# First attention's weighted sum: head by head in four column tiles, both key groups in one bank

## The chip, the cores and the metric

The kernel runs on one core of a Trainium2 chip. The metric is the device time of one execution in microseconds (us); the time before is the median of three runs, 3813.15 us, from 3805.92 to 3814.63 us. A measurement of this kernel can tell a change from none when it is over about 0.2%.

## What is computed

The program is two transformer layers over 32 batches of 56 tokens, each with a cross attention and a feed-forward part. The change touches only the first layer's cross attention. Cut to what matters, for each batch:

```python
q = _ln((x @ Wq + bq).reshape(b, s1, H, HD), qn_w, qn_b)        # 56 tokens, 16 heads of 16
k, v   = keys and values of 1484 context rows                    # main key group
k_dca, v_dca = keys and values of the last 16 context rows       # second key group
ctx     = softmax(q k^T * SCALE) @ v
ctx_dca = softmax(q k_dca^T * SCALE) @ v_dca
ctx = ctx + DCA_WEIGHT * ctx_dca                                  # DCA_WEIGHT = 1
return ctx @ Wo + bo
```

Each softmax is over its own key group, so the two results are divided by their own sums before they are added.

## The kernel before, in words

Each engine runs its own instruction list, and semaphores order them. `layer0_attention` loops over pairs of batches: the first pair is unrolled, 14 pairs are a hardware loop, the last pair is unrolled again. A batch has 12 slots, one for each chunk of 124 main keys. In slot j TensorE computes the scores of chunk j (`scores`, `scored`, L749), ScalarE takes their exponential into `probs` (L928), and one slot later TensorE multiplies the exponentials by the values (`values`, which calls `weighted`, L741) into one PSUM bank, `O`, where the sum over chunks builds up. Scores may not be computed before ScalarE has read the scores of two chunks earlier, and ScalarE may not overwrite `probs` before the weighted sum of two chunks earlier is done.

Between these, the slots carry small units. `SLOTS0` gives for each slot the units that run before and after its weighted sum. Some of them belong to the batch itself: SD (scores of the second key group), PD (its weighted sum), ODT (its result turned), and OT, C, Y (the previous batch's result turned, turned again and projected). The others prepare the next batch: T (rows turned), K0, V0, K1, V1 (keys and their norm, in two halves), W0, W1, WD (values), M0 to M7 (largest score of each pair of heads) and R (the shift row). All units share three PSUM banks in turn (`Ring`): a piece may be written when the piece three places earlier has been read by ScalarE or VectorE. VectorE normalises the keys after slots 3 and 5, SyncE then copies them by DMA into `key_stack` (L709 for the high halves, L713 for the low halves), and M4 to M7 wait for the second half's copies. The next batch's scores need its shift row, which VectorE writes at the end of the batch (L1029).

The weighted sum before takes heads in pairs, eight float32 matmuls for each chunk. A matmul has the values and a column of ones of both heads (34 columns) as weights and the exponentials of both heads (112 columns) as the moving side, so it also computes each head's values with the other head's exponentials. Pairs alternate between two column tiles of the array, output partitions 0 to 33 and 64 to 97. In the trace each float32 matmul is two weight loads and two matmul records. After the last chunk VectorE copies the bank (two copies, L949), TensorE turns it (OT, four transposes, L809), and VectorE takes reciprocals, sets the unwanted cross terms to zero with `col_parity` (L963), multiplies (L967) and adds. The second key group does all of this by itself, with a bank of the ring, its own copies, transposes (ODT) and divisions; its result is added in `att_half` (L1016).

Of the kernel before, what the change touches and what calls it, by code (L numbers as in the profile page):

```python
# [59 lines left out]
PW = 2 * VW  # L60
PSPAN = 64 + PW

# [134 lines left out]
def make_persistent(k):  # L197
# [30 lines left out]
    with ExitStack() as s:  # L228
        k.probs = [k.sbuf(s, f"probs{i}", [P, 2, HALF]) for i in range(2)]
        with ExitStack() as s1:  # L230
            k.heads_n = k.sbuf(s1, "heads_n", [P, QT, DC])
            k.heads_t = k.sbuf(s1, "heads_t", [DC, HEADS, 2, SEQ])
        with ExitStack() as s0:
            k.values_a = k.sbuf(s0, "values_a", [CH0, CHUNKS, HPAIRS * PW])
            k.rows_raw = k.sbuf(s0, "rows_raw", [CH0, CHUNKS, DC])
            k.sums_t = k.sbuf(s0, "sums_t", [P, HALF])
            k.sums_dt = k.sbuf(s0, "sums_dt", [P, HALF])
# [114 lines left out]
def layer0_memory(k, s):  # L352
# [9 lines left out]
    k.col_parity = sb("col_parity", [TT, 2])  # L362
# [23 lines left out]
    k.values = [k.values_a, sb("values_b", [CH0, CHUNKS, HPAIRS * PW])]  # L386
# [3 lines left out]
    k.values_d = [sb(f"values_d{i}", [DCA, HPAIRS * PW]) for i in range(2)]  # L390
# [5 lines left out]
    k.rsum, k.rpar, k.rsum_d, k.rpar_d = (sb(n, [TT, HPAIRS, 2]) for n in ("rsum", "rpar", "rsum_d", "rpar_d"))  # L396
    k.parts, k.parts_d = (sb(n, [TT, HPAIRS, 2, HD0]) for n in ("parts", "parts_d"))
    k.att_d, k.att_half, k.att = (sb(n, [TT, HPAIRS, HD0]) for n in ("att_d", "att_half", "att"))
# [4 lines left out]
def setup(k):  # L403
# [10 lines left out]
    with nc.Block() as block:  # L414
# [23 lines left out]
        def _(g):  # L438
# [3 lines left out]
            g.memset(k.col_parity[:, :], 1.0).then_inc(pool_own, 1)  # L442
            g.memset(k.rep16[:, :], 0.0).then_inc(pool_own, 1)
            g.wait_ge(pool_own, 5)
# [4 lines left out]
            blocks = ((heads, HD0, [[-HD0, 8], [0, HD0]]), (k.row_parity3[:, :, :], HD0, [[-2 * HD0, 3], [-HD0, 2]]),  # L449
                      (k.col_parity[:, :], SEQ, [[-SEQ, 2]]))  # L450
# [6 lines left out]
            g.wait_ge(pool_own, 10)  # L457
# [8 lines left out]
            g.wait_ge(pool_own, 17)  # L466
# [26 lines left out]
        def _(v):  # L493
# [14 lines left out]
            v.wait_ge(pool_own, 17)  # L508
# [38 lines left out]
        def _(pe):  # L547
            pe.wait_ge(pool_own, 17)
# [34 lines left out]
        def _(a):  # L583
# [6 lines left out]
            a.wait_ge(pool_own, 17)  # L590
# [41 lines left out]
def pieces0(unit):  # L632

    if unit in ("PD", "OT", "ODT", "Y"):
        return 1, "v"
# [24 lines left out]
def layer0_attention(k):  # L660
    nc, i = k.nc, k.i
    (full, free_a, free_v, s_full, shift_done, exp_done, pv_done, rstd, khat, keys_fin, hi_done, lo_done, q_ready, dup_rows, row_ready,
     o_read, rs_own, rsd_own, att_ready, resid_done, loaded, consts) = k.sems(*("a0_" + n for n in (
         "shared_full", "shared_free_a", "shared_free_v", "scores_full", "shift_done", "exp_done", "pv_done", "rstd", "khat", "keys_fin", "hi_done",
         "lo_done", "q_ready", "dup_rows", "row_ready", "o_read", "rs_own", "rsd_own", "att_ready", "resid_done",
# [6 lines left out]
    CONSTS = 8  # L672
# [12 lines left out]
    def pair_block(bank, m):  # L685

        at = 64 * (m % 2)
        return k.bank(bank, (at, at + PW), TT, (m // 2) * TT)

    with nc.Block() as block:  # L690
# [45 lines left out]
        def _(pe):  # L736
            def weighted(bank, values, probs, n, start, stop):

                flat = probs[0:n, :, :].rearrange("p h c -> p (h c)")
                for m in range(HPAIRS):  # L740
                    last = pe.matmul(pair_block(bank, m), values[:, m * PW:(m + 1) * PW],  # L741
                                     flat[:, m * TT:(m + 1) * TT], start=start and m < 2, stop=stop,
                                     skip_group_check=True)
                return last
# [9 lines left out]
            def piece(part, pair, key, batch):  # L754
# [44 lines left out]
                elif name == "PD":  # L799
                    pe.wait_ge(free_a, ring.was_read(part, pair, (odd, "SD", 1)))  # L800
                    last = weighted(at, k.values_d[odd], k.probs_d, DCA, True, True)
                elif name in ("OT", "ODT"):
                    src = k.sums_t if name == "OT" else k.sums_dt
                    if name == "OT":
                        pe.wait_ge(o_read, batch)
                    else:
                        pe.wait_ge(free_v, ring.was_read(part, pair, (odd, "PD", 0)))
                    for n in range(HPAIRS // 2):
                        last = pe.transpose(k.bank(at, (0, TT), PSPAN, n * P), src[0:PSPAN, n * TT:(n + 1) * TT],  # L809
# [30 lines left out]
            def values(batch, odd, j):  # L840

                pe.wait_ge(exp_done, CHUNKS * batch + j + 1)
                if j == 0:
                    pe.wait_ge(dup_rows, batch + 1)
                    at_least(pe, o_read, batch)
                weighted(O, k.values[odd][:, j, :], k.probs[j % 2], CH0, j == 0, j == CHUNKS - 1
                         ).then_inc(pv_done, 1)
# [97 lines left out]
        def _(v):  # L945
            def copy_sums(dst, bank):

                for at in (0, 64):
                    last = v.tensor_copy(dst[at:at + PW, :], k.bank(bank, (at, at + PW), HALF))  # L949
                return last  # L950
# [5 lines left out]
            def divided(at, read, count, own, rsum, rpar, parts):  # L956


                tiles = k.bank(at, (0, TT), BANK).rearrange("p (m c) -> p m c", c=64)[:, :, 0:PW].rearrange(
                    "p m (e s) -> p m e s", s=VW)  # L960
                v.reciprocal(rsum[:, :, :], tiles[:, :, :, HD0]).then_inc(own, 1)
                v.wait_ge(own, 3 * count + 1)
                v.tensor_tensor(rpar[:, :, :], rsum[:, :, :],  # L963
                                k.col_parity[:, :].unsqueeze(1).to_broadcast([TT, HPAIRS, 2]), ALU.mult
                                ).then_inc(own, 1)
                v.wait_ge(own, 3 * count + 2)
                v.tensor_tensor(parts[:, :, :, :], tiles[:, :, :, 0:HD0],  # L967
                                rpar[:, :, :].unsqueeze(3).to_broadcast([TT, HPAIRS, 2, HD0]), ALU.mult
                                ).then_inc(free_v, 1)
                v.wait_ge(free_v, read)  # L970
# [29 lines left out]
            def piece(part, pair, odd, name, b, batch):  # L1000
# [3 lines left out]
                if name == "PD":  # L1004
                    last = copy_sums(k.sums_dt, at)
                elif name == "ODT":
                    divided(at, read, batch, rsd_own, k.rsum_d, k.rpar_d, k.parts_d)
                    v.tensor_tensor(k.att_d[:, :, :], k.parts_d[:, :, 0, :], k.parts_d[:, :, 1, :], ALU.add
                                    ).then_inc(rsd_own, 1)
                    return  # L1010
                elif name == "OT":
                    prev = batch - 1
                    at_least(v, att_ready, prev)
                    divided(at, read, prev, rs_own, k.rsum, k.rpar, k.parts)
                    v.wait_ge(rsd_own, 3 * prev + 3)
                    v.tensor_tensor(k.att_half[:, :, :], k.parts[:, :, 0, :], k.att_d[:, :, :], ALU.add  # L1016
                                    ).then_inc(rs_own, 1)
# [1531 lines left out]
```

## Time and profile before

| what | us |
|---|---|
| median of three runs | 3813.15 |
| the profiled execution | 3814.59 |
| its span (first to last instruction) | 3812.8 |
| first attention in it, about | 175 to 1838 |
| TensorE matmuls busy in the span | 3186.0 (84%) |
| VectorE busy | 2479.0 (65%) |
| ScalarE busy | 2062.5 (54%) |

The profile is one execution. The profiled execution's time is its span and 1.8 us around it. A busy time counts when at least one instruction of the engine ran; matmuls overlap each other, so a busy TensorE can still have room. The granted clock is the share of 2.4 GHz that TensorE got: 1.0 is 2.4 GHz, 0.5 is 1.2 GHz.

### The profile page before, as it was taken

What the parts mean: (1) busy time and instruction counts of PE and PEld (TensorE: products, weight loads), DVE (VectorE), ACT (ScalarE), POOL (GpSimd) and SP (SyncE); (2) the same over time, 40 slices, a digit from 0 to 9 for tenths busy, and PEclk for the clock granted to TensorE, in tenths of its full rate; (3) what the DMA queues carried; (4) which work ended last, traced back from release to release, by engine and by line L of the source; (5) the groups of instructions that cost most, each with busy time, mean ns of one, the idle gap of its engine ahead of it and who ended that gap; (6) DMA issues with size and microseconds to landing.
All of it is one profiled execution on the core that took longest, in us unless ns stands there. A gap on an engine that the chain in (4) does not pass through costs nothing. (4 is left out here: it accounts for less than half of the span.)

```text
span 3812.8 us, 76231 instructions
## 1 busy us (share of the span) xinstructions
PE 3186.0 (84%) x27634; PEld 2266.9 (59%) x27634; DVE 2479.0 (65%) x3680; ACT 2062.5 (54%) x2759; POOL 989.0 (26%) x611
## 2 busy tenths in 40 slices
PE   3698998888888988889543889999999999999756
PEld 1365665556565665555422467777777777777556
DVE  6366666665566666666688667777777777777411
ACT  2365665566555665556313366666666666666411
POOL 5000000000000000000324055555555555555311
PEclk9699999999999999999766899999999999999878
DMA  1222222222222222222200321111111111110124
GB/s 48 64 64 62 67 54 56 61 65 63 50 62 60 67 64 51 61 59 59 79 0 16 133 99 46 42 42 55 50 42 42 42 46 53 47 42 34 64 88 141
DMA packets 137978, 223.06 MB, mean 59 GB/s; under 512 B 22391, under 2 KB 98968, under 8 KB 136505
## 3 DMA queue, kind: packets, MB, share of 16 engines
q1 hardware_dynamic: 135257, 215.00, 19.7%
q0 software_dynamic: 2528, 5.12, 0.4%
q8 instruction: 166, 2.72, 0.3%
q14 instruction: 27, 0.22, 0.0%
HBM read 119.59 MB, written 22.21 MB: 37 GB/s over the span
## 5 line engine op out<-in xcount | busy, mean ns | idle before, releaser
L2170 POOL TENSOR_TENSOR probs_lo<-probs,probs_hi 125x896 f16<-125x896 f32 x384 | 733.9, 1911 | 742.4 <-ACT probs_hi L2004 742.4
L1998 ACT ACTIVATE probs<-shifted,mask_bias 125x896 f32<-125x896 f32 x384 | 400.1, 1042 | 489.3 <-DVE shifted L2045 484.4
L928 ACT ACTIVATE probs<-psum 124x896 f32<-124x896 f32 x384 | 354.5, 923 | 559.9 <-PE psum L749 559.9
L1026 DVE TENSOR_REDUCE maxima<-psum 112x1 f32<-112x496 f32 (+1 forms) x1024 | 473.1, 538 | 59.2 <-PE psum L790 59.2
L1905 PE MATMUL psum<-rows_hi,probs_hi 125*128 125x129 f16 x2688 | 479.1, 221 | 18.1 <-POOL probs_lo L2170 11.3
L2092 DVE CUSTOM_DVE_ANT_0 masked<-psum,bias_row 128x1500 bf16<-128x1500 f32 x224 | 385.3, 1720 | 142.4 <-PE psum L1862 132.0
L1909 PE MATMUL psum<-rows_hi,probs_lo 125*128 125x129 f16 x2688 | 477.8, 221 | 0.0
L1907 PE MATMUL psum<-rows_lo,probs_hi 125*128 125x128 f16 x2688 | 477.0, 220 | 0.0
L2045 DVE TENSOR_TENSOR shifted<-psum,shift 125x896 f32<-125x896 f32 x384 | 417.4, 1087 | 60.8 <-PE psum L1890 60.4
L2004 ACT ACTIVATE probs_hi<-shifted,mask_bias 125x896 f16<-125x896 f32 x384 | 394.3, 1027 | 0.0
L1890 PE MATMUL psum<-q_hi,ctx_hi 128*125 128x448 f16 x768 | 279.9, 364 | 44.6 <-DVE shifted L2045 33.6
L790 PE MATMUL psum<-key_stack,q_diag 96*112 96x496 f16 (+1 forms) x768 | 270.6, 407 | 53.6 <-DVE maxima L1026 41.0
L749 PE MATMUL psum<-q_diag,key_stack 128*124 128x112 f16 (+1 forms) x3328 | 269.1, 227 | 43.3 <-issue 38.1
L749 PEld LDWEIGHTS psum<-q_diag,key_stack 128*124 128x124 f16 (+1 forms) x3328 | 243.9, 138 | 99.8 <-issue 80.7
L1905 PEld LDWEIGHTS psum<-rows_hi,probs_hi 125*128 125x128 f16 x2688 | 263.2, 98 | 66.9 <-POOL probs_lo L2170 29.5
L1907 PEld LDWEIGHTS psum<-rows_lo,probs_hi 125*128 125x128 f16 x2688 | 264.3, 98 | 20.1 <-issue 0.2
L1890 PE MATMUL psum<-q_lo,ctx_hi 128*125 128x448 f16 x768 | 271.0, 353 | 0.0
L1890 PE MATMUL psum<-q_hi,ctx_lo 128*125 128x448 f16 x768 | 271.0, 353 | 0.0
L1909 PEld LDWEIGHTS psum<-rows_hi,probs_lo 125*128 125x128 f16 x2688 | 263.2, 98 | 0.0
L975 DVE TENSOR_TENSOR kc<-kc,krs 128x1536 f32<-128x1536 f32 x64 | 112.4, 1757 | 220.5 <-ACT krs L918 220.5
L775 PE MATMUL psum<-ksq,same_head 128*128 128x512 f32 x384 | 185.0, 618 | 43.7 <-ACT ksq L900 43.7
L1092 POOL TENSOR_TENSOR q_diag<-q_stack,row_parity 96x896 f16<-96x896 f32 (+1 forms) x32 | 53.6, 1676 | 594.1 <-PE psum L749 593.9
(378 smaller groups left out, 5799.6 us busy)
## 6 DMA issues: line engine op xcount, KB each, us to landing
key_stack<-key_hi SPq DMA_DIRECT2D x512, 96.0 KB, 2.1
key_stack<-key_lo SPq DMA_DIRECT2D x256, 96.0 KB, 2.1
rows<-in_ctx_dram SPq DMA_DIRECT2D x32, 750.0 KB
bias_row<-bias_scratch SPq DMA_DIRECT2D x32, 750.0 KB, 4.0
rows_raw<-in_ctx_dram SPq DMA_DIRECT2D x96, 248.0 KB
w<-in_L_ffn_w_dram SPq DMA_DIRECT2D x16, 1024.0 KB, 8.0
q_hi_scratch<-q_stage_hi SPq DMA_DIRECT2D x4, 1792.0 KB, 5.7
q_lo_scratch<-q_stage_lo SPq DMA_DIRECT2D x4, 1792.0 KB, 9.6
```

Source lines behind the costliest of these rows:

```text
L749: last = pe.matmul(dst[:, (m % 4) * TT:(m % 4 + 1) * TT], k.key_stack[odd][:, m, b, cols], k.q_diag[odd][:, m, :, :], start=True, stop=True)
L928: a.activation(k.probs[j % 2][0:CH0, :, :], scores_bank(j, (0, CH0)), ACT.Exp, scale=SCALE0 / (UP * UP)).then_inc(exp_done, 1)
L1026: last = v.tensor_reduce(k.maxima[:, m, c:c + 1], k.bank(at, (0, TT), hi - lo, lo), AX.X, ALU.max)
L1890: last = pe.matmul(dst, ctx, q[odd][:, h * HALF:(h + 1) * HALF], start=(n == 0), stop=(n == 2))
L1905: pe.matmul(dst[:, t // 3, at:at + DC + 1], p_hi, rows_hi, start=(j == 0 and t % 3 == 0), stop=False, skip_group_check=True)
L1907: pe.matmul(dst[:, t // 3, at:at + DC], p_hi, rows_lo, start=False, stop=False, skip_group_check=True)
L1909: last = pe.matmul(dst[:, t // 3, at:at + DC + 1], p_lo, rows_hi, start=False, stop=(j == CHUNKS - 1), skip_group_check=True)
L1998: a.activation(k.probs[j % 2][0:CH1, :, :].rearrange("p h c -> p (h c)"), src, ACT.Exp, bias=bias, scale=SCALE1 / (UP * UP)).then_inc(p_do ...
L2004: a.activation(k.probs_hi[j % 3][:, :], src, ACT.Exp, bias=bias, scale=SCALE1 / (UP * UP)).then_inc(hi_done, 1)
L2045: v.tensor_tensor(k.shifted[j % 2][:, :, :], k.banks(S, 2, (0, CH1), HALF), k.shift1[odd][0:CH1, :].rearrange("p (h c) -> p h c", h=2), AL ...
L2092: v.tensor_tensor_reduce(k.masked[:, :, :], shared(3, (0, P), SPAN1), k.bias_row[:, :, :], 1.0, -3e38, ALU.add, ALU.max, k.max_f[:, m:m + ...
L2170: g.tensor_tensor(k.probs_lo[j % 3][:, :], k.probs[j % 2][0:CH1, :, :].rearrange("p h c -> p (h c)"), k.probs_hi[j % 3][:, :], ALU.subtrac ...
```

## The change

The weighted sum is taken head by head. One matmul has one head's values and ones (17 columns) as weights and that head's exponentials (56 columns) as the moving side; there are 16 for each chunk instead of 8, in four column tiles that start at output partitions 0, 32, 64 and 96. Cross terms are no longer computed. The main key group uses columns 0 to 223 of bank `O` and the second key group columns 224 to 447 of the same bank, so PD and ODT are gone from the slots and from the ring. The second group's weighted sum (`values_dca`) comes in slot 1, behind the main group's first one. At the batch's end VectorE reads the bank in one copy of 113 partitions (before: two of 34, and two more for the second group), OT turns four blocks of 113 by 112 (before: 98 by 112, and four more in ODT), and one reciprocal, one multiplication and one addition finish both groups. The multiplications by `col_parity`, `att_half`, and the three instructions that made `col_parity` are gone. One matmul of zeros over the whole bank is added ahead of the loop, since the copy also reads partitions that no head writes.

```diff
-SLOTS0 = {0: (["SD"], ["T"]), 1: (["PD"], ["OT"]), 2: (["K0"], ["ODT"]), 3: (["V0"], ["K1"]),
+SLOTS0 = {0: (["SD"], ["T"]), 1: ([], ["OT"]), 2: (["K0"], []), 3: (["V0"], ["K1"]),
...
+def head_at(r, g):
+    return 2 * (4 * (r // 2) + g) + r % 2
...
-    def pair_block(bank, m):
-        at = 64 * (m % 2)
-        return k.bank(bank, (at, at + PW), TT, (m // 2) * TT)
+    def head_block(r, g, at):
+        return k.bank(O, (32 * g, 32 * g + VW), SEQ, at + r * SEQ)
...
-            def weighted(bank, values, probs, n, start, stop):
+            def weighted(values, probs, n, at, start, stop):
                 flat = probs[0:n, :, :].rearrange("p h c -> p (h c)")
-                for m in range(HPAIRS):
-                    last = pe.matmul(pair_block(bank, m), values[:, m * PW:(m + 1) * PW],
-                                     flat[:, m * TT:(m + 1) * TT], start=start and m < 2, stop=stop,
-                                     skip_group_check=True)
+                for r in range(4):
+                    for g in range(4):
+                        h = head_at(r, g)
+                        last = pe.matmul(head_block(r, g, at), values[:, h * VW:(h + 1) * VW],
+                                         flat[:, h * SEQ:(h + 1) * SEQ], start=start and r == 0, stop=stop,
+                                         skip_group_check=True)
                 return last
...
-                elif name == "PD":
-                    pe.wait_ge(free_a, ring.was_read(part, pair, (odd, "SD", 1)))
-                    last = weighted(at, k.values_d[odd], k.probs_d, DCA, True, True)
-                elif name in ("OT", "ODT"):
...
+                elif name == "OT":
+                    pe.wait_ge(o_read, batch)
+                    for n in range(4):
+                        last = pe.transpose(k.bank(at, (0, TT), PSPAN, n * P), k.sums_t[0:PSPAN, n * TT:(n + 1) * TT],
                                             k.ident[0:PSPAN, 0:PSPAN])
...
+            def values_dca(part, pair, odd):
+                wait_alone(k, pe, free_a, ring.was_read(part, pair, (odd, "SD", 1)))
+                weighted(k.values_d[odd], k.probs_d, DCA, HALF // 2, False, True)
...
                             values(batch - 1, 1 - odd, CHUNKS - 1)
+                        if j == 1:
+                            values_dca(part, pair, odd)
...
             pe.wait_ge(consts, CONSTS)
+            pe.matmul(k.bank(O, (0, P), HALF), k.sums_t[:, 0:P], k.sums_t[:, :], start=True, stop=True)
...
-                copy_sums(k.sums_t, O).then_inc(o_read, 1)
+                v.tensor_copy(k.sums_t[0:PSPAN, :], k.bank(O, (0, PSPAN), HALF)).then_inc(o_read, 1)
...
+                    tiles = k.bank(at, (0, TT), BANK).rearrange("p (s m c) -> p s m c", s=2, c=32)
+                    v.reciprocal(k.rsum[:, :, :], tiles[:, :, :, HD0]).then_inc(rs_own, 1)
+                    v.wait_ge(rs_own, prev + 1)
+                    v.tensor_tensor(k.parts[:, :, :, :], tiles[:, :, :, 0:HD0],
+                                    k.rsum[:, :, :].unsqueeze(3).to_broadcast([TT, 2, HPAIRS, HD0]), ALU.mult
+                                    ).then_inc(free_v, 1)
+                    v.wait_ge(free_v, read)
+                    v.tensor_tensor(k.att[:, :, :], k.parts[:, 0, :, :], k.parts[:, 1, :, :], ALU.add
                                     ).then_inc(att_ready, 1)
```

## Rows read from the trace of the kernel before

**Rows 1.** Stretches: length, each engine's busy us, TensorE's clock, DMA share, GB/s; first attention
```profile
175.00:1838.00 1663.00, 1488.13 (x13373) 998.87 (x13372) 1047.30 (x1870) 988.50 (x1528) 67.06 (x61) 0.97 0.25 59
```

**Rows 2.** The same view from one shift row's end (L1029) to the next
```profile
860.13:911.32 51.19, 45.75 (x420) 30.57 (x420) 33.28 (x59) 31.46 (x49) 2.22 (x2) 1.00 0.26 62
911.32:966.48 55.16, 48.47 (x420) 32.67 (x422) 34.04 (x62) 31.68 (x49) 2.22 (x2) 0.96 0.24 59
966.48:1018.49 52.01, 47.10 (x428) 31.48 (x424) 33.30 (x59) 31.46 (x49) 2.22 (x2) 0.98 0.25 61
1392.48:1443.04 50.56, 45.76 (x420) 30.57 (x420) 33.29 (x59) 31.46 (x49) 2.22 (x2) 1.00 0.26 63
```

**Rows 3.** Timeline, first slots of a batch: start, us, engine, line, count [idle before <-releaser]
```profile
861.39 0.96 PE L741 MATMUL psum<-probs,values_a 124*34 124x112 f32 x16
862.29 1.49 PE L763 MATMUL psum<-ident,rows_raw 124*128 124x124 f32 x12
...
864.45 0.96 PE L741 MATMUL psum<-probs_d,values_d 16*34 16x112 f32 x16
...
865.34 0.96 PE L741 MATMUL psum<-probs,values_b 124*34 124x112 f32 x16
...
866.23 0.55 PE L809 MATMUL psum<-ident,sums_t 98*112 98x98 f32 x4
...
867.27 0.92 ACT L928 ACTIVATE probs<-psum 124x896 f32<-124x896 f32 x1 [1.79 <-PE psum L749]
...
868.16 0.68 ACT L900 ACTIVATE kc<-psum,bias_c 128x496 f32<-128x496 f32 x1
...
870.74 0.55 PE L809 MATMUL psum<-ident,sums_dt 98*112 98x98 f32 x4
...
872.12 2.84 PE L775 MATMUL psum<-ksq,same_head 128*128 128x512 f32 x6 [0.38 <-ACT ksq L900]
```

**Rows 4.** Timeline, middle of the same batch, SyncE's DMA queue among the engines
```profile
895.61 2.42 SPq L713 DMA_DIRECT2D key_stack<-key_lo  x4
...
901.49 0.83 PE L790 MATMUL psum<-key_stack,q_diag 96*112 96x496 f16 x3 [1.64 <-DVE maxima L1026]
901.91 7.41 DVE L1026 TENSOR_REDUCE maxima<-psum 112x1 f32<-112x496 f32 x16 [1.15 <-PE psum L790]
```

**Rows 5.** Line 713 in that batch: from issue to landing
```profile
DMA to landing us min/median/max: 2.1/2.2/4.0
```

**Rows 6.** Timeline of 20 ns, from 902.24, and of another 20 ns, from 902.36
```profile
902.25 0.29 PE L741 MATMUL psum<-probs,values_b 124*34 124x112 f32 x2
...
902.25 0.39 PE L741 MATMUL psum<-probs,values_b 124*34 124x112 f32 x4
```

**Rows 7.** Line 775 in that batch: shortest, median, longest ns, first and last start
```profile
L775 PE MATMUL psum<-ksq,same_head x12: 592/592/692, 872.1 to 883.3; 128*128 128x512 f32 x12
```

**Rows 8.** Timeline where the pair loop goes back to its start
```profile
1017.42 0.96 PE L741 MATMUL psum<-probs,values_b 124*34 124x112 f32 x16
...
1021.38 1.94 PE L749 MATMUL psum<-q_diag,key_stack 128*124 128x112 f16 x16 [3.00 <-issue]
...
1023.25 1.71 PE L741 MATMUL psum<-probs,values_b 124*34 124x112 f32 x16
```

**Rows 9.** Timeline of the last batch and of what follows it
```profile
1828.97 0.96 PE L741 MATMUL psum<-probs,values_b 124*34 124x112 f32 x16
1829.08 0.92 ACT L928 ACTIVATE probs<-psum 124x896 f32<-124x896 f32 x1 [0.56 <-PE psum L749]
...
1830.45 0.96 PE L741 MATMUL psum<-probs,values_b 124*34 124x112 f32 x16
...
1835.50 1.26 DVE L949 COPY sums_t<-psum 34x448 f32<-34x448 f32 x2 [13.13 <-PE psum L741]
...
1837.75 0.17 DVE L963 TENSOR_TENSOR rpar<-rsum,col_parity 112x16 f32<-112x16 f32 x1
...
1838.42 0.29 DVE L1016 TENSOR_TENSOR att_half<-parts,att_d 112x128 f32<-112x128 f32 x1
```

More of the change, by code:

```diff
@@ L59 @@
 VW = HD0 + 1
-PW = 2 * VW
-PSPAN = 64 + PW
+PSPAN = 96 + VW
 class Turns:
@@ L389, in layer0_memory @@
     k.krs = sb("krs", [P, 3, BANK])
-    k.values_d = [sb(f"values_d{i}", [DCA, HPAIRS * PW]) for i in range(2)]
+    k.values_d = [sb(f"values_d{i}", [DCA, HEADS * VW]) for i in range(2)]
     k.rows_d = sb("rows_d", [DCA, DC])
@@ L395, in layer0_memory @@
     k.probs_d = sb("probs_d", [DCA, 2, HALF])
-    k.rsum, k.rpar, k.rsum_d, k.rpar_d = (sb(n, [TT, HPAIRS, 2]) for n in ("rsum", "rpar", "rsum_d", "rpar_d"))
-    k.parts, k.parts_d = (sb(n, [TT, HPAIRS, 2, HD0]) for n in ("parts", "parts_d"))
-    k.att_d, k.att_half, k.att = (sb(n, [TT, HPAIRS, HD0]) for n in ("att_d", "att_half", "att"))
+    k.rsum = sb("rsum", [TT, 2, HPAIRS])
+    k.parts = sb("parts", [TT, 2, HPAIRS, HD0])
+    k.att = sb("att", [TT, HPAIRS, HD0])
     k.att_t = sb("att_t", [P, 2, 2, SEQ])
@@ L632, in pieces0 @@
 def pieces0(unit):
-    if unit in ("PD", "OT", "ODT", "Y"):
+    if unit in ("OT", "Y"):
         return 1, "v"
@@ L662, in layer0_attention @@
     (full, free_a, free_v, s_full, shift_done, exp_done, pv_done, rstd, khat, keys_fin, hi_done, lo_done, q_ready, dup_rows, row_ready,
-     o_read, rs_own, rsd_own, att_ready, resid_done, loaded, consts) = k.sems(*("a0_" + n for n in (
+     o_read, rs_own, att_ready, resid_done, loaded, consts) = k.sems(*("a0_" + n for n in (
          "shared_full", "shared_free_a", "shared_free_v", "scores_full", "shift_done", "exp_done", "pv_done", "rstd", "khat", "keys_fin", "hi_done",
-         "lo_done", "q_ready", "dup_rows", "row_ready", "o_read", "rs_own", "rsd_own", "att_ready", "resid_done",
+         "lo_done", "q_ready", "dup_rows", "row_ready", "o_read", "rs_own", "att_ready", "resid_done",
          "loaded", "consts")))
@@ L671, in layer0_attention @@
     STACKS = 12
-    CONSTS = 8
+    CONSTS = 7
     S, O, SHARED = 0, 4, 5
@@ L798, in piece @@
                     last = scored(k.bank(at, (0, DCA), HALF), b, odd, 2, slice(SPAN0, BANK))
-                elif name == "PD":
-                    pe.wait_ge(free_a, ring.was_read(part, pair, (odd, "SD", 1)))
-                    last = weighted(at, k.values_d[odd], k.probs_d, DCA, True, True)
-                elif name in ("OT", "ODT"):
[L803 to L809, printed above, removed]
+                elif name == "OT":
+                    pe.wait_ge(o_read, batch)
+                    for n in range(4):
+                        last = pe.transpose(k.bank(at, (0, TT), PSPAN, n * P), k.sums_t[0:PSPAN, n * TT:(n + 1) * TT],
                                             k.ident[0:PSPAN, 0:PSPAN])
@@ L845, in values @@
                     at_least(pe, o_read, batch)
-                weighted(O, k.values[odd][:, j, :], k.probs[j % 2], CH0, j == 0, j == CHUNKS - 1
+                weighted(k.values[odd][:, j, :], k.probs[j % 2], CH0, 0, j == 0, j == CHUNKS - 1
                          ).then_inc(pv_done, 1)
+            def values_dca(part, pair, odd):
+                wait_alone(k, pe, free_a, ring.was_read(part, pair, (odd, "SD", 1)))
+                weighted(k.values_d[odd], k.probs_d, DCA, HALF // 2, False, True)
             def body(part, pair):
@@ L945, in _ @@
         def _(v):
[L946 to L950, printed above, removed]
             def read_sums(batch):
                 v.wait_ge(pv_done, CHUNKS * batch + CHUNKS)
-                copy_sums(k.sums_t, O).then_inc(o_read, 1)
[L956 to L970, printed above, removed]
+                v.tensor_copy(k.sums_t[0:PSPAN, :], k.bank(O, (0, PSPAN), HALF)).then_inc(o_read, 1)
             def normalise_keys(nb, h):
@@ L1003, in piece @@
                 ring.wait_full(v, part, pair, key)
[L1004 to L1011, printed above, removed]
+                if name == "OT":
                     prev = batch - 1
                     at_least(v, att_ready, prev)
[L1014 to L1017, printed above, removed]
-                    v.wait_ge(rs_own, 3 * prev + 3)
-                    v.tensor_tensor(k.att[:, :, :], k.parts[:, :, 1, :], k.att_half[:, :, :], ALU.add
+                    tiles = k.bank(at, (0, TT), BANK).rearrange("p (s m c) -> p s m c", s=2, c=32)
[6 more added lines that the diff above has]
+                    v.tensor_tensor(k.att[:, :, :], k.parts[:, 0, :, :], k.parts[:, 1, :, :], ALU.add
                                     ).then_inc(att_ready, 1)
```

25 lines of the change are left out of this document (10 added, 15 removed).

## The prediction, made before the change was run

> **What bounds the kernel now.** I first asked how much of the time the change can reach. The stretches view gives first attention 1663 us and TensorE matmuls busy in 1488 of them, at clock 0.97 [rows 1]. That is 90%, but a busy share does not say that a shorter matmul makes a shorter batch, so I cut the stage at the end of each shift row. One batch takes 50.56 us where the granted clock is 1.00, 52.01 where it is 0.98, and 55.16 where the loop goes back to its start and the clock is 0.96 [rows 2]. All 32 batches repeat one pattern; 13 of the 31 windows, the first and the last of these four among them, have clock 1.00.
>
> Then I followed one batch at full clock in the timeline to see which engine is late at each point. At its start TensorE works without a gap from the first scores through the last chunk's weighted sum of the batch before (861.39), T, scores, PD (864.45), the first weighted sum (865.34) and OT to the scores that ScalarE's exponential at 867.27 waits for; ScalarE stood idle 1.79 us for them [rows 3]. Three weighted sums lie in that stretch. From 868.16 the next thing late is ScalarE, which reads the keys K0 piece by piece; V0 waits for its squares (0.38 us), and so it goes on over K1, V1 and VectorE's normalising to SyncE's copies at 895.61. M4 waits 1.64 us at 901.49, and VectorE is idle 1.15 us before the maxima that need M4 and then busy for 7.41 us, up to the shift row [rows 4]. The view names VectorE as what released M4, but the copies of the low halves were issued from 895.61 to 898.03 and take up to 4.0 us to land [rows 5], so the last of them land just about when M4 starts. So M4 waits for the transfer.
>
> The path of a batch is thus: TensorE (about 6 us), ScalarE and VectorE by turns, the DMA, VectorE's maxima, shift row. Of 13 weighted sums in a batch only three are on it.
>
> **The change part by part.**
>
> *The weighted sum.* I looked at its records in the finest timeline. Two records start within 20 ns and together take 0.29 us; with two more it is 0.39 [rows 6]. Two column tiles so run at the same time, and a pair costs 0.10 us more: 0.29 + 7 x 0.10 = 0.99, near the 0.96 shown for all 16 records. Is that 0.10 the streaming of 112 columns? A record of 512 columns takes 592 ns [rows 7], one of 112 about 290, hence (592 - 290) / 400 = 0.76 ns for a column and 0.085 us for 112; up to 0.015 us of a step may be fixed. After the change a chunk has 32 records of 56 columns. If four tiles run at the same time there are 8 steps of 0.05, first to last 0.35 us where it was 0.70. The next unit now starts 0.89 us after the first record (865.34 to 866.23); it would start after 0.54, and up to 0.05 earlier since the last record streams half as long. With the fixed part in each step it is 0.59. So a weighted sum is worth 0.30 to 0.40 us; I take 0.36, nearer to the row of the step itself. The bounds, since no row shows four narrow tiles: two at a time give 15 x 0.05 + 0.19 = 0.94, no gain; one at a time gives 31 x 0.05 + 0.19 = 1.74, or 0.85 us more than now.
>
> *On the path of a batch.* 3 x 0.36 = 1.08. Off it: OT reads 113 columns where it had 98, 4 x 15 x 0.76 ns = 0.05; and T's second and third pieces use the places of SD, which ScalarE must have read, so T can't move up by all of 0.36, about 0.1. That leaves 0.93 a batch. The ten other weighted sums are hidden: those of slots 3 and 4 and ODT (0.55) behind ScalarE's reading of the keys, later ones behind the DMA, where a faster TensorE only reaches M4 sooner and waits longer (1.64 becomes about 2.4), and those from slot 7 on behind VectorE's maxima. If that cover were gone, they would be worth 10 x 0.36 more. For the 30 batches between the first and the last: 28 us.
>
> *Places and waits moved.* PD and ODT leave the ring, so the place of OT (866.23) is next used by the third piece of K0, which ScalarE needs only after two pieces that it reads from 868.16 on; VectorE has two instructions to do on OT in between. The second group's sum now comes behind the first main one and waits for ScalarE's reading of SD; T's later pieces, done at 863.8, already need that reading, so the wait is over before the first weighted sum starts. Behind it stand OT and the scores. No DMA moves. Nothing in it costs.
>
> *VectorE.* Two copies, a division and an addition go. VectorE waits for others in this part of the batch, so this is worth nothing in the middle, and the copy of 0.63 us has time: the last chunk's sum ends at 862.35 and OT runs at 866.23. If it were late, OT would show it. POOL's three setup instructions are covered by loads. The matmul of zeros is 2 records of 448 columns, about 0.8 us, while TensorE waits for the first rows; without that cover it costs 0.8, or 1.6 at half clock.
>
> *Where the loop goes back.* TensorE stands idle 3.00 us for its instructions, and then its weighted sum takes 1.71 us in place of 0.96, which is half clock [rows 8]. The body of two batches grows by 2 x 13 x 32 = 832 instructions over 2 x 840 now (the counts in [rows 2]); I leave the 3.00 as it is, and if it grew with the body by half, 13 x 1.5 = 20 us would be lost, which would bring the forecast to the case of no gain.
>
> *The ends.* The last batch prepares no other, so it runs at TensorE's pace: 1.48 us a slot (1828.97 to 1830.45), with ScalarE busy 0.92 and idle 0.56 [rows 9]. Here 0.36 counts in full: 11 x 0.36 = 4.0, and ODT 0.3. In the tail one copy of 0.63, `rpar` and `att_half` go: 0.63 + 0.17 + 0.29 and their waits, 1.2 us. Sum: 28 + 4.3 + 1.2 = 33.5 us.
>
> *The clock.* TensorE would be busy for 13 x 0.36 + 0.55 = 5.2 us less in a batch: 40.5 of 49.6, 82% for 90%. In this trace the clock falls after an idle stretch of TensorE, as at the loop's start, and a batch that isn't a loop's first and yet shows 0.98 is 52.01 - 50.56 = 1.45 longer. Thirteen batches have no such stretch now. With less work in each I expect most to get one; I take 9 x 1.45 = 13, between 0 and 13 x 1.45 = 19. Net gain 33.5 - 13 = 20.5.
>
> The profiled execution took 3814.59 us, 1.44 above the median of the runs shown. 3814.59 - 20.5 = 3794.1, and the same less 1.44 is 3793 us.
>
> **The rivals.**
>
> *No gain in the weighted sum (0.22).* The narrow records start two at a time, or there is a floor under each start: 0.94 us in place of 0.89. What is left is the tail's 1.2 us: about 3812. For it: the trace has never more than two starting at once. Against it: it has no program with more than two tiles, either. The Trainium skill, TensorE: Matmul & The Clock Gate, in the section "Wait — 56ns, not 53.3ns?", says that matmuls start no closer than about 25 ns however few columns they have; by it a weighted sum would be an estimated 31 x 0.025 + 0.19 = 0.97 us, and the change would gain nothing. The Trainium skill, TensorEngine Tiling (Array Packing), section "Instruction Overhead", likewise gives each matmul some 60 cycles of overhead and advises against tiling a dimension that is small already. The trace doesn't agree for matmuls in different column tiles: two start within 20 ns [rows 6].
>
> *The clock takes it back (0.10).* This one ends on the other side. Its place is the two spots of a batch where TensorE waits: the batch's start and M4. If all 13 undisturbed batches get a slow start (19 us) and the longer wait at M4 sets off a second slow stretch in each of 30 (43.5 us), the loss is 62.5 against 33.5: 29 slower, 3842 us. It decides from 33.5 / 1.45 = 23 new slow stretches on. For it: the falls of the clock in the trace follow idle TensorE. Against it: behind M4 VectorE's maxima set the pace, so that a slow TensorE there may stay hidden.
>
> *The narrow tiles run one after another (0.05).* 0.85 us more in three sums of 30 batches is 76, and the last batch adds 9: 3898 us. The pairs that start together speak against it.
>
> *More than forecast (0.03).* No clock lost and a sum worth 0.40, and some of the hidden ones surface: 30 x 1.15 + 6 = 41, 3772 us or less.
>
> **How the numbers follow.** The forecast (0.60) spans 0.75 to 1.15 us a batch, 22 to 35 us, with 5.5 of the ends, less 0 to 19 for the clock: 9 to 40 us, 3773 to 3804. A measurement tells a change from none at about 0.2%, 7.6 us. Faster, under 3805.5: 0.55 of the forecast's 0.60 and the 0.03, 0.58. Same, up to 3820.8: 0.05 of the forecast, the 0.22 without a gain, together 0.27. Slower: 0.10 and 0.05, 0.15. The range is the forecast's and the case without gain, 3772 to 3818.
>
> **What would show it.** Right: records of 56 columns, 32 of them in about 0.6 us, four starting within some 20 ns, the next unit 0.52 to 0.55 after the first; ScalarE's idle before the third exponential down from 1.79 to about 0.8; full-clock batches of about 49.6 us; M4's wait up to about 2.4; slots of the last batch 1.12. Wrong: starts 25 ns apart or in twos; more windows under clock 1.00 than 9 new ones, or slow matmuls behind M4; a longer stop than 3.00 at the loop's start.

## The result, and the profile after

The changed kernel takes 3843.51 us (median of six runs, 3835.17 to 3858.24) against 3811.7 of the kernel before: a ratio of 1.0096, 95% interval 1.0073 to 1.0118. It is slower by about 36 us (by the ratio) where 20 less were forecast, and lies outside the range. The difference is in first attention: from its first shift row to its last one it takes 1677.5 us where the kernel before takes 1642.6. In the view of stretches, from the first shift row's end to the last one, then single batches (columns as in [rows 1]):

```profile
168.01:1845.46 1677.45, 1394.04 (x19367) 921.81 (x19367) 936.03 (x1576) 977.56 (x1518) 68.75 (x62) 0.90 0.24 59
870.05:919.42 49.37, 42.13 (x624) 27.67 (x624) 29.66 (x51) 31.27 (x49) 2.22 (x2) 0.98 0.27 65
919.42:976.55 57.13, 45.41 (x628) 30.16 (x628) 30.58 (x53) 31.78 (x49) 2.22 (x2) 0.89 0.23 57
976.56:1027.78 51.22, 44.26 (x624) 29.35 (x624) 29.96 (x50) 31.15 (x49) 2.22 (x2) 0.90 0.26 63
```

TensorE is busy for less time than in [rows 1], and at clock 0.90 where it had 0.97. With two levels, a mean of 0.90 is a fifth of the stretch at half clock, some 335 us, where 0.97 is about 100. The third line is a batch behind the loop's return: 57.13 us, and 55.16 in [rows 2]. The second is a batch with nearly full clock: 49.37, less than any of [rows 2]. Of the 31 batches none has clock 1.00, where 13 had it. So the change does shorten a batch, and two things take it back.

What was forecast of the weighted sum itself came true. The same slots as in [rows 3], in the batch of the second line:

```profile
874.83 0.59 PE L742 MATMUL psum<-probs,values_b 124*17 124x56 f32 x32
...
875.34 0.58 PE L742 MATMUL psum<-probs_d,values_d 16*17 16x56 f32 x32
875.86 0.60 PE L803 MATMUL psum<-ident,sums_t 113*112 113x113 f32 x4
...
876.94 0.92 ACT L930 ACTIVATE probs<-psum 124x896 f32<-124x896 f32 x1 [1.09 <-PE psum L750]
```

All 32 records take 0.59 us, the next unit starts after 0.51 to 0.52 where it was 0.89, and ScalarE's wait fell from 1.79 to 1.09. In the last batch the slots follow at 1.10 us, where [rows 9] has 1.48:

```profile
1861.74 0.59 PE L742 MATMUL psum<-probs,values_b 124*17 124x56 f32 x32
...
1862.84 0.59 PE L742 MATMUL psum<-probs,values_b 124*17 124x56 f32 x32
```

At the loop's return, the place of [rows 8], TensorE now waits 4.82 us in place of 3.00, and nothing that the profile shows releases it:

```profile
918.24 0.59 PE L742 MATMUL psum<-probs,values_b 124*17 124x56 f32 x29
918.25 1.18 DVE L1004 TENSOR_SCALAR q_diag<-psum 2x448 f16<-2x448 f32 x2 [0.54 <-PE psum L796]
...
923.65 1.84 PE L750 MATMUL psum<-q_diag,key_stack 128*124 128x112 f16 x15 [4.82 <-issue]
```

The page's list of DMA queues has one for instructions. Its line was 166 transfers and 2.72 MB before, 16 KB each; now it reads

```profile
q8 instruction: 226, 3.70, 0.4%
```

and in the two microseconds behind this return's branch (918.50 to 920.50) the DMA view has two of them, where the kernel before had one behind each of its returns (nine in a whole turn of its loop, and 12 or 13 now):

```profile
q8 instruction: 2, 0.03, 11.9%
```

### The profile page after: what moved, and what is told of

It is laid out like the page before. It is cut to its first block and busy times, and to the rows that moved or that the text cites. A ratio compares the mean times of both kernels' runs of the same rounds, so it can differ in the third digit from the quotient of the medians.

```text
span 3846.1 us, 88682 instructions
## 1 busy us (share of the span) xinstructions
PE 3107.6 (81%) x34164; PEld 2203.5 (57%) x34164; DVE 2369.6 (62%) x3391; ACT 2060.8 (54%) x2759; POOL 986.7 (26%) x608
## 5 line engine op out<-in xcount | busy, mean ns | idle before, releaser
L791 PE MATMUL psum<-key_stack,q_diag 96*112 96x496 f16 (+1 forms) x768 | 299.1, 444 | 89.1 <-DVE maxima L1001 66.0
L750 PE MATMUL psum<-q_diag,key_stack 128*124 128x112 f16 (+1 forms) x3328 | 296.2, 241 | 70.2 <-issue 58.6
L750 PEld LDWEIGHTS psum<-q_diag,key_stack 128*124 128x124 f16 (+1 forms) x3328 | 268.4, 150 | 132.7 <-issue 110.0
L791 PEld LDWEIGHTS psum<-key_stack,q_diag 96*112 96x112 f16 x768 | 100.6, 138 | 216.3 <-DVE maxima L1001 174.8
```

What stands on the lines that cost most here:

```text
L750: last = pe.matmul(dst[:, (m % 4) * TT:(m % 4 + 1) * TT], k.key_stack[odd][:, m, b, cols], k.q_diag[odd][:, m, :, :], start=True, stop=True)
L791: last = pe.matmul(k.bank(at, (0, TT), n), k.q_diag[nxt][0:PARTS, m, :, :], k.key_stack[nxt][0:PARTS, m, b, 0:n], start=True, stop=True)
```

## The experiments

The clock theory says: TensorE has less to do, its clock falls, and that costs more than the path gives. Its rival: TensorE waits for instructions, 2708 a pair of batches in the trace where it had 1900. All runs stand beside runs of the kernel before on the same chip; a ratio is to that kernel.

**The work given back, off the path.**

```diff
+            def filler():
+                for r in range(4):
+                    for g in range(4):
+                        pe.matmul(k.bank(O, (32 * g, 32 * g + VW), SEQ, HALF), k.ident[0:CH0, 0:VW],
+                                  k.ident[0:CH0, 0:SEQ], start=False, stop=True, skip_group_check=True)
...
                             values(batch, odd, j - 1)
+                            if 2 <= j <= 10:
+                                filler()
```

> The changed kernel with nine dummy weighted sums a batch added: after the weighted sums of slots 2 to 10 TensorE does the same 32 records again with the identity as data, into columns 448 to 503 of bank O that nobody reads. TensorE gets back about 9 x 0.52 = 4.7 us of work a batch, all of it where it waits for others anyway. The clock theory (less work for TensorE lets its clock fall to 1.2 GHz for 329 us of first attention instead of 93, and that costs more than the shorter path gives): half-clock time falls to about 100 us or less, odd batches go from 51.6 to about 50, and the time to 3775 to 3800 us, below both kernels. The rival theory (TensorE waits for its instructions, since the loop body has 832 more of them): 1152 more instructions make it slower still, 3860 us or more. A second rival (four tiles or the order of the units delay another engine): 3843 or slightly above.

Measured: 3817.5 us, ratio 1.0029 (1.0016 to 1.0041); first attention's clock rose to 0.95:

```profile
170.51:1809.08 1638.57, 1428.08 (x28295) 986.79 (x28295) 936.80 (x1577) 979.90 (x1518) 68.74 (x62) 0.95 0.25 61
```

More work for TensorE made the changed kernel some 26 us faster, as the clock theory says, but less than expected: it isn't below the kernel before. The 1152 more instructions did no harm by their number. Not all of the 26 us is the clock's: nine of the 13 returns have the shorter wait here where the changed kernel has one (in the table of returns further down), an estimated 10 us.

**Two tiles at a time.**

```diff
-                for r in range(4):
-                    for g in range(4):
+                for r, g in [(r, g) for half in range(2) for r in range(4) for g in (2 * half, 2 * half + 1)]:
```

> The changed kernel with the order of the 16 matmuls of a weighted sum altered: first all of column tiles 0 and 1, then all of tiles 2 and 3. The instructions are the same in number and shape. The clock theory: if only two tiles run at a time, a weighted sum takes about 0.9 us again, TensorE is as busy as in the kernel before, the clock stays up (about 100 us at half clock), and the time is 3800 to 3815 us: slower matmuls make the kernel faster by 30 us. The rival of the instructions: the number is unchanged, so 3843 us or, with the path longer by 3 x 0.36 in 30 batches, 3875.

Measured: 3817.5 us, ratio 1.0028 (1.0017 to 1.0039), clock 0.95. The next unit starts 0.72 us after a sum's first record (the second two tiles begin before the first two are done), so each sum is 0.2 slower and the kernel some 26 us faster than the changed one. Two sums, and the stage:

```profile
1400.92 0.80 PE L741 MATMUL psum<-probs,values_b 124*17 124x56 f32 x32
...
1401.64 0.79 PE L741 MATMUL psum<-probs_d,values_d 16*17 16x56 f32 x32
170.19:1820.36 1650.17, 1403.85 (x19367) 956.77 (x19367) 933.26 (x1577) 978.67 (x1518) 68.75 (x62) 0.95 0.25 60
```

The waits at the return are as long as in the changed kernel (4.8 to 5.4 us from the branch to the first matmul, all 13), so this gain isn't the return's; it goes with the clock.

**Less work in the kernel before.** The first of two ways leaves matmuls out:

```diff
-            def weighted(bank, values, probs, n, start, stop):
+            def weighted(bank, values, probs, n, start, stop, pairs=HPAIRS):
...
-                for m in range(HPAIRS):
+                for m in range(pairs):
...
-                weighted(O, k.values[odd][:, j, :], k.probs[j % 2], CH0, j == 0, j == CHUNKS - 1
+                weighted(O, k.values[odd][:, j, :], k.probs[j % 2], CH0, j == 0, j == CHUNKS - 1,
+                         1 if 2 <= j <= 8 else HPAIRS).then_inc(pv_done, 1)
```

> The kernel before, with seven of the eight head pairs left out of the weighted sums of chunks 2 to 8 (the output lacks them). TensorE has 7 x 0.7 = 4.9 us less work in a batch, all of it hidden behind other engines, and 2 x 7 x 28 fewer instructions in the loop. The clock theory: slower, since the clock falls as in the changed kernel but the path gains nothing: 300 us or more at half clock and 3840 to 3890 us. The rival theories: the same or faster, 3790 to 3812 us.

Measured: 3756.07 us, ratio 0.9849 (0.9826 to 0.9873): 51 us faster, against the clock theory. The windows show why both theories were too narrow; all of first attention and a batch behind a return:

```profile
170.33:1777.70 1607.37, 1420.91 (x10021) 885.59 (x10021) 1042.97 (x1852) 974.07 (x1518) 68.74 (x62) 0.93 0.25 60
895.13:944.83 49.70, 43.54 (x326) 27.24 (x326) 34.02 (x62) 31.56 (x49) 2.22 (x2) 1.00 0.26 63
```

The clock did fall (0.97 to 0.93), and the 13 batches of the loop that have no return before them got longer, from 51.1 us on average at clock 0.99 to 52.3 at 0.91. But a batch behind a return now takes 49.70 us, not 55: the wait is gone. The body has 1508 instructions in the trace, and in the whole run there are 44 instruction transfers, none between the returns:

```profile
q8 instruction: 44, 0.72, 0.1%
```

So this loop stays in place, and the one of 1900 instructions is brought in again at every turn. To part the two causes, the second way keeps every instruction and takes columns away:

```diff
+                    cols = 8 if thin else TT
-                    last = pe.matmul(pair_block(bank, m), values[:, m * PW:(m + 1) * PW],
-                                     flat[:, m * TT:(m + 1) * TT], start=start and m < 2, stop=stop,
+                    last = pe.matmul(pair_block(bank, m)[:, 0:cols], values[:, m * PW:(m + 1) * PW],
+                                     flat[:, m * TT:m * TT + cols], start=start and m < 2, stop=stop,
```

> The kernel before with all its instructions, but with 8 columns in place of 112 in the matmuls of the weighted sums of chunks 2 to 8 (the output lacks the rest). TensorE's work falls by about 7 x 0.65 = 4.5 us a batch, all of it hidden, and the number of instructions and the return stay as they are. Clock theory: half-clock time goes from 93 to 250 us or more, the odd batches from 51.0 to 52.4 as in the lightened kernel, the time to 3830 to 3850 us. Instructions only: 3800 to 3812 us, as before.

Measured: 3854.26 us, ratio 1.0135 (1.011 to 1.016). Work taken from TensorE where others set the pace makes the kernel 52 us slower, with instructions and loop unchanged (each return has one transfer and takes 3.6 to 4.1 us, as before); it is a little more than expected:

```profile
171.26:1856.54 1685.28, 1469.26 (x13059) 973.20 (x13059) 1049.42 (x1852) 975.86 (x1518) 68.75 (x62) 0.88 0.24 58
```

**Dummies behind the maxima.**

```diff
                 last.then_inc(full, 1)
+                if name[0] == "M":
+                    for _ in range(3):
+                        pe.matmul(k.bank(O, (0, P), 64, HALF), k.ident_bf[:, :], k.ident_bf[:, 0:64],
+                                  start=False, stop=True, skip_group_check=True)
```

> The changed kernel with three dummy bfloat16 matmuls of 64 columns after each of the 24 pieces of the maxima (M0 to M7), into unread columns of bank O: about 24 x 0.09 = 2 us more for TensorE a batch, only in the stretch where VectorE sets the pace. The clock theory: the half-clock stretches at 40 to 55 us of a batch (100 us in all) and part of those at the batch's start go, 150 to 230 us at half clock in all and 3805 to 3830 us. The rival of the instructions: 288 more of them in the loop body, 3850 us or more.

Measured: 3914.53 us, ratio 1.0276 (1.0258 to 1.0294). That looks like the rival, but first attention got shorter:

```profile
168.50:1805.58 1637.08, 1398.49 (x21607) 967.48 (x21607) 936.91 (x1580) 976.04 (x1518) 68.76 (x62) 0.94 0.25 61
```

The time went in the second layer's attention, where nothing was edited: one turn of its loop takes 95.4 us where it takes 86.9 in the changed kernel, 13 x 8.55 = 111 us in all. Without these the run would lie at an estimated 3803 us, just below the clock theory's range. In a stretch of that loop (2500 to 2700) the DMA view shows

```profile
q8 instruction: 19, 0.31, 0.7%
```

and none in the changed kernel; over the 13 turns it is 117 transfers here and none in any other run. The loop has 1623 instructions in the traces. One transfer is a block of 256 instructions: the two written-out kernels below differ by 13027 instructions in their traces and by 51 transfers, 255 for each. Counted in the compiled program from the start of TensorE's list, this loop lies in 7 blocks in the changed kernel and in every other run, and in 8 here, since 864 instructions more (by the traces) stand ahead of it.

**TensorE's loop written out.** The other engines keep theirs.

```diff
-            pair_loop(pe, body)
+            for pair in range(PAIRS):
+                body("first" if pair == 0 else "last" if pair == PAIRS - 1 else "mid", pair)
```

> The kernel before with TensorE's loop written out. Instructions: the 3.0 us wait and the half-clock stretch behind it go from 13 batches, 13 x 4.2 = 55 us: 3755 us, all batches at 50.6 to 51 us. If the written-out changed kernel is then faster by 20 us or more, the path gain is real and the loop's return was what took it; if it is equal or slower, the clock took it. If nothing moves here, the wait at the return was not for instructions.

> The changed kernel with TensorE's loop over pairs of batches written out (its instructions run in one straight line; the other engines keep their loops). So far three causes stand against each other. Instructions: where the loop goes back TensorE waits 4.8 us for its next instructions, before the change 3.0, since the body grew from 1901 to 2709 instructions; the wait goes with the loop, the 13 batches behind a return get as short as the others, 13 x 5.3 = 69 us: 3775 us. Clock: half-clock stretches stay in the other batches (51.6 us each on average, 49.4 where there is hardly any); if they are an aftermath of the returns they go as well, 3740 to 3750 us. No gain of the path: not below the written-out kernel of before.

Measured: before 3736.72 us, ratio 0.9823 (0.9798 to 0.9848); changed 3737.7, ratio 0.9823 (0.9797 to 0.985). The loop cost the kernel before some 67 us and the changed one about 105; without it they are equal. Most of that is the return: the 13 batches behind one are 4.4 us shorter on average in the kernel before (55.5 to 51.1) and 6.9 in the changed one (57.6 to 50.7). The loop's other batches gain about 1 us each in both, and why isn't shown. The kernel before written out, two batches at full clock (the second place of a pair, then the first) and the stage:

```profile
1436.09:1485.87 49.78, 45.91 (x420) 30.46 (x420) 33.24 (x60) 31.46 (x49) 2.22 (x2) 1.00 0.27 64
1485.87:1536.56 50.69, 46.83 (x424) 31.01 (x424) 34.05 (x61) 31.68 (x49) 2.22 (x2) 1.00 0.26 63
170.89:1739.24 1568.35, 1445.29 (x13059) 961.41 (x13059) 1040.50 (x1852) 978.51 (x1518) 68.74 (x62) 0.99 0.26 63
```

The changed kernel written out, two batches at full clock (the second place of a pair, then the first), the stage, and a batch of the second place with half-clock stretches:

```profile
528.24:577.03 48.79, 41.10 (x624) 26.56 (x624) 29.78 (x51) 31.16 (x49) 2.22 (x2) 1.00 0.27 66
274.61:323.83 49.22, 42.01 (x628) 27.11 (x628) 30.60 (x52) 31.49 (x49) 2.22 (x2) 1.00 0.27 66
170.11:1743.18 1573.07, 1349.96 (x19367) 882.12 (x19367) 936.35 (x1576) 974.73 (x1518) 68.75 (x62) 0.94 0.26 63
1136.84:1188.96 52.12, 44.37 (x624) 29.47 (x624) 30.07 (x51) 31.27 (x49) 2.22 (x2) 0.90 0.25 62
```

At full clock the change saves 1.0 us in the second place of a pair and 1.5 in the first, about 31 x 1.25 = 39 us. Yet the stage is 4.7 us longer, with clock 0.94 for 0.99, and 28 of its 31 batches are under clock 1.00 where 10 are in the kernel before written out. So the clock takes an estimated 44 us, in a program without a return.

> The changed kernel with TensorE's loop written out and the nine dummy weighted sums a batch of the filler kernel. If the clock still costs the written-out changed kernel something, this is faster than it: batches of 49.6 to 50 us throughout, 3725 to 3745 us. If instructions are all there is to it, it equals the written-out changed kernel or is slower, since TensorE must bring in 32 x 576 more instructions.

Measured: 3755.14 us, ratio 0.9875 (0.9852 to 0.9898), 17 us slower than without the filler. This expectation failed. The clock rose from 0.94 to 0.96, but batches at full clock take 49.2 us and more where they took 48.8 and 49.2, and the last batch, where TensorE sets the pace, takes 27.4 us from the last shift row to its result where it took 18.8: here the dummy sums lie in part on the path. Whether bringing in their instructions costs something too isn't shown.

**The loop moved.** What lengthens the wait from 3.0 to 4.8 us, its size or its place? Nothing of the work changes here; tiny matmuls ahead of the loop push it along the list (75 for the changed kernel, 33 for the one before).

```diff
             pe.wait_ge(consts, CONSTS)
+            for _ in range(75):
+                pe.matmul(k.bank(O, (0, 16), 16, HALF), k.ident_bf[0:16, 0:16], k.ident_bf[0:16, 0:16],
+                          start=True, stop=True, skip_group_check=True)
```

> The changed kernel with 150 idle TensorE instructions (75 tiny matmuls into unread columns) ahead of the loop, so that the loop lies elsewhere in the instruction stream. TensorE's instructions come in blocks of 256 (16 KB). In the changed kernel the loop's end lies 17 instructions into a block, and at each return two blocks are fetched at the same time, 0.65 and 1.0 us after the branch, each in about 1.9 us; TensorE starts again 5.1 us after the branch. Before the change the end lies at 0.84 of a block, one block is fetched in 1.1 us and TensorE starts after 3.8 us. Here the end lies at 0.65. If the second fetch is what the place of the loop's end brings: one fetch, start after 3.8 to 4.0 us, 13 x 1.25 = 16 us gained, 3820 to 3830 us. If the longer wait goes with the size of the body: no change, 3843 us.

Measured: 3798.78 us, ratio 0.9976 (0.996 to 0.9991). The same work is now faster than in the kernel before, by 46 us against where the changed kernel was. That is more than the 16 expected. The wait alone, from the branch to the first matmul, is 1.1 us shorter on average, 15 us in all. But the batches behind a return are 3.0 us shorter (57.6 to 54.6), 39 us in all: the rest goes with the clock, 0.92 for 0.89 in these batches. The DMA view has one instruction transfer behind a return (1325.80 to 1328.30), and the wait is short:

```profile
1329.66 1.84 PE L750 MATMUL psum<-q_diag,key_stack 128*124 128x112 f16 x15 [3.49 <-issue]
```

The 13 returns of four kernels in their traces (from the branch to the first matmul of the next batch):

```
kernel               branch in its block   one transfer          two transfers at once
before               216                   13 x 3.57 to 4.15     none
changed               17                    1 x 3.72             12 x 4.80 to 5.34
changed, filler       17                    9 x 3.63 to 4.19      4 x 4.80 to 5.18
changed, moved       167                   13 x 3.54 to 4.05     none
```

The places in a block are counted in the compiled program; the traces show only by how much they differ. One transfer takes 0.9 to 1.4 us; of two at once the second takes up to 2.3. The filler kernel has the larger body and both cases in one run, so it is the second transfer and not the size. Its branch has the changed kernel's place, though, and nine of its returns have one transfer: the place alone doesn't settle it.

> The kernel before with 66 idle TensorE instructions ahead of the loop, so that the loop's end moves from 0.84 of a block to 0.10. Place of the end: two fetches at each return, start 5.1 us after the branch in place of 3.8, 13 x 1.25 = 16 us lost, about 3825 us, with nothing of the change in the kernel. Size of the body: as before, 3810 us.

Measured: 3833.58 us, ratio 1.0074 (1.0057 to 1.009): slower by the expected size and more, but not by the expected way. Each return has one transfer and starts after 3.6 to 4.1 us. What is new is a second wait:

```profile
915.69 1.66 PE L749 MATMUL psum<-q_diag,key_stack 128*124 128x112 f16 x13 [2.74 <-issue]
...
918.85 0.44 PE L749 MATMUL psum<-q_diag,key_stack 128*16 128x112 f16 x3 [1.50 <-issue]
```

By the count, the loop's start now has only 83 instructions left in its block, against 148 before the move. Behind each of the 13 returns TensorE waits 1.2 to 2.0 us again among its first scores, until a transfer is in that started about 0.5 us after its first matmul. I take it that the block is used up before the next one is there; the records don't show it. That the end's place alone brings the second transfer isn't shown either: here the end lies 25 into a block, and the next block came 2.3 us ahead of the branch.

**Both causes met.**

> The changed kernel with the order of the two-tile kernel (tiles 0 and 1, then 2 and 3; there the next unit started 0.72 us after a sum's first record, between 0.52 and 0.89) and TensorE's loop written out. Clock theory: TensorE is busy 0.2 us longer in each sum, less half-clock time than in the written-out changed kernel (175 us), perhaps 60; batches of 49.1 to 49.5 us: 3700 to 3715 us, faster than both written-out kernels (3737). If the path alone counts: 3 x 0.2 x 31 = 19 us slower than 3737.

Measured: 3733.63 us, ratio 0.98 (0.978 to 0.982), not told apart from the written-out kernels, and above the expected 3700 to 3715: the clock rose (0.97 for 0.94 in the written-out changed kernel), and the longer sums on the path, an estimated 3 x 0.2 x 31 = 19 us, cost about as much. The last one takes the edits of the written-out loop and of the dummies behind the maxima, and the order by two tiles in the hidden sums alone:

```diff
+                order = [(r, g) for half in range(2) for r in range(4) for g in (2 * half, 2 * half + 1)] if by_two else [
+                    (r, g) for r in range(4) for g in range(4)]
...
+                         1 <= j <= 10).then_inc(pv_done, 1)
```

> The changed kernel with TensorE's loop written out, four tiles at a time in the three sums on the path (chunks 11 and 0 and the second group), the two-tile order in the ten hidden ones, and three dummy bfloat16 matmuls of 64 columns behind each piece of the maxima. Clock theory: the half-clock stretches at 40 to 50 us shrink and the path keeps its gain: batches of 48.9 to 49.3 us, 3690 to 3710 us. If the dummies delay the maxima: 3720 us or more.

Measured: 3724.48 us, ratio 0.9769 (0.9748 to 0.979), the lowest median of all: by the ratios 0.5% below the written-out changed kernel although TensorE has more to do. From the run just before it is not clearly told apart (the intervals meet at 0.978). Less was gained than expected. Its stage:

```profile
171.20:1729.50 1558.30, 1395.55 (x21605) 992.18 (x21603) 934.21 (x1576) 977.88 (x1518) 68.75 (x62) 0.98 0.26 64
```

## Why the prediction was wrong

*The weighted sum: right.* Forecast 0.36 saved each, measured 0.37 to 0.38; four records start within 20 ns, and neither the floor under starts nor the one-after-another case came.

*The path of a batch: right, somewhat small.* Forecast 0.93 us, measured 1.0 and 1.5 by the place in a pair, at full clock without a return. ScalarE's wait fell to 1.09, not to the 0.8 foretold. M4's wait didn't grow to 2.4 as foretold: in the full-clock batch of the written-out changed kernel TensorE waits 1.27 there.

*The ends: right at full clock.* Slots of the last batch 1.10 for the forecast 1.12. From the last shift row to the last batch's result the written-out pair takes 24.8 and 18.8 us, 6.1 saved where 5.5 were forecast; in the looped kernels it is 26.05 and 22.65, with the changed one's last batch at clock 0.78 for 0.96.

*The clock: right mechanism, wrong size.* The forecast took 9 x 1.45 = 13 us. In the written-out pair the clock costs about 44 us, since nearly all batches get slow stretches, not nine more, and some lose over 3 us (52.12 for 48.79), not 1.45. I had the other-sided rival at 0.10, deciding from 23 new slow stretches. Its time, 3842, is near the measured one, but by chance: the clock alone doesn't give it, as the moved kernel shows, which has the same work and is faster than before.

*The step that failed: "I leave the 3.00 as it is".* The sum has the return at nothing, without a reason. Its wait went from 3.0 to 4.8 us, and the loop now costs 105 us where it cost 67: 38 us more. Some 15 of them are the wait itself; the rest goes mostly with the lower clock in the batches behind it (0.89 for 0.95). The text named that risk, but tied it to the growth of the body. The runs show a second transfer at the return in its place, and moving the loop by 75 tiny matmuls takes 46 us back with the body as large as it was. What place of the code brings the second transfer stays open.

The account, as an estimate from these runs: 39 us gained in the batches and 6 at the end, about as much lost by the clock, since the written-out kernels are equal, and 38 lost at the loop: 38 slower, where 36 were measured. With the path and the clock at these sizes and no loss at the loop the change would have come out at no gain; the loop makes it a loss.

## What to carry to other kernels

Where a loop's body doesn't stay in place, look at the idle time put down to "issue" behind its return and at the instruction queue's transfers before and after any edit that changes the number of instructions, even ahead of another loop; a per cent either way can be the place of the code, and a few idle instructions, or writing the loop out, tell it from the edit's own worth. And before work is taken from TensorE where others set the pace, read the granted clock of the stretch: only work taken from the path is a gain, and work taken from elsewhere can be a loss.

## What was not expected of the hardware

- Loops of 1508 and 1623 instructions brought in none while they ran. A loop of 1900 brought in nine blocks at every turn, and so did the one of 1623 in the run with dummies behind the maxima, where by the count it lies over 8 blocks of 256 and not 7. The Trainium skill, Runtime: NRT & Kernel Launch, section "Instruction fetch mechanics", says that a taken branch whose target isn't at hand forces a transfer and stalls. The trace agrees: one transfer of about 1.1 us, and 3.6 to 4.2 us from the branch to the first matmul.
- Moving unchanged code by 150 instructions was worth 46 us (1.2%), by 66 instructions 27 us the other way in the kernel before.
- The same matmuls with fewer columns, off the path, made the kernel 52 us slower. The Trainium skill, TensorE: Matmul & The Clock Gate, section "HAM oscillation — how this bites in real kernels", tells of a loop whose matmuls are too short for the waits between them and whose clock falls in each turn; the runs here agree in that the clock falls (0.97 to 0.88 in first attention).
- Narrow float32 matmuls in four column tiles start 5 to 8 ns apart in the trace of the changed kernel, and the next four 49 ns after the first (the sum at 874.83).
